# Last stage's attention: VectorE evicts the fourth turned head and takes its norm work in another order

### What is the reference?

```python
def _rmsnorm(x, g):
    return x * jax.lax.rsqrt(jnp.mean(x * x, axis=-1, keepdims=True) + EPS) * g

nx = _rmsnorm(X, g1)
Q = (nx @ Wq.T).reshape(B, S, H, dk).transpose(0, 2, 1, 3)      # H = 4, dk = 32
Kc = nx @ Wkc.T
Vc = nx @ Wvc.T
scores = jnp.einsum('bhsd,btd->bhst', Q, Kc) * scale
attn = jax.nn.softmax(scores, axis=-1)
out = jnp.einsum('bhst,btd->bhsd', attn, Vc)
out = out.transpose(0, 2, 1, 3).reshape(B, S, d) @ Wo.T
X = X + out
nx = _rmsnorm(X, g2)
logits = nx.reshape(-1, d) @ Wr.T + expert_bias
...
```

### Which lines change?

The fourth turned head (h = 3) is evicted by VectorE at the start of its step in place of ScalarE, with a semaphore of its own, `pt3`. The statistics of the next first norm come after the four maxima, the normalizing product comes ahead of the LDX statistics and of the first norm's scaling, and ScalarE waits for the second norm's transposes before it evicts `hT`. One semaphore that was used once in an earlier stage (`prep_b`) is merged with `prep`; that part is left out here.

```diff
@@ -1567,7 +1567,7 @@
         NRT = 22
         SLOTS_D = PAIRS * NE
         OVERLAP = {B + 2: (0, 2), B + 3: (2, 4), B + 4: (4, 6)}
-        SD = signals("z za qk_mm qk v_mm v s_mm mx:4 ex:8 ri rc pt_mm:4 pt:4 av ro rs at wo z1 lg_mm lg")
+        SD = signals("z za qk_mm qk v_mm v s_mm mx:4 ex:8 ri rc pt_mm:4 pt:3 pt3 av ro rs at wo z1 lg_mm lg")
         LD, LD2, LDX = norm_signals(0, ve=3), norm_signals(1, ve=3), norm_signals(2)
         SE = signals("h1 h3 th a c w2 sc", "moe_", batches=SLOTS_D)
         SF = signals("hh hl acc:8 z2 y x", "moe_", batches=PAIRS)
@@ -1599,7 +1599,10 @@
 
             def turned(b, h):
                 pe.wait_ge(SD["ex"], SD.n("ex", b * 8 + 2 * h + 2))
-                pe.wait_ge(SD["pt"], SD.n("pt", b * HD + h - 1))
+                if h == 1:
+                    pe.wait_ge(SD["pt3"], SD.n("pt3", b))
+                else:
+                    pe.wait_ge(SD["pt"], SD.n("pt", b * 3 + (0, 0, 1, 2)[h]))
                 for c in range(NT):
                     for t in range(NT):
                         ins = nc.tensor.transpose(banks[4 + h % 2][:, c * T + t * 128:c * T + (t + 1) * 128],
@@ -1607,7 +1610,8 @@
                 ins.then_inc(SD["pt_mm"], 1)
 
             def attended(b):
-                pe.wait_ge(SD["pt"], SD.n("pt", b * HD + HD))
+                pe.wait_ge(SD["pt"], SD.n("pt", b * 3 + 3))
+                pe.wait_ge(SD["pt3"], SD.n("pt3", b + 1))
                 pe.wait_ge(SD["v"], SD.n("v", b + 1))
                 pe.wait_ge(LD["h"], LD.n("h", b + 3))
                 pe.wait_ge(LD2["h"], LD2.n("h", b - 1))
@@ -1700,7 +1704,8 @@
                     pe.wait_ge(SE["c"], SE.n("c", g - 1))
                     pe.wait_ge(SE["sc"], SE.n("sc", g - 3))
                     if g < 4:
-                        pe.wait_ge(SD["pt"], SD.n("pt", B * HD))
+                        pe.wait_ge(SD["pt"], SD.n("pt", B * 3))
+                        pe.wait_ge(SD["pt3"], SD.n("pt3", B))
                     for t in range(2 * NT):
                         ins = nc.tensor.matmul(banks[4 + q][:, t * 128:(t + 1) * 128],
                                                hidd[:, q, t * 128:(t + 1) * 128], w2D[:, e, :],
@@ -1739,9 +1744,10 @@
                 a, s, o, c5 = i - 1, i - 2, i - 3, i - 5
                 if live(o):
                     turned(o, 2)
-                    turned(o, 3)
                 if live(a):
                     act.wait_ge(LD["tp"], LD.n("tp", a + 1))
+                    if live(c5):
+                        act.wait_ge(LD2["tp"], LD2.n("tp", c5 + 1))
                     act.wait_ge(SD["v_mm"], SD.n("v_mm", a - 1))
                     nc.scalar.activation(hT[:, a % 2, :], banks[6][:, 0:T], ACT.Copy, scale=col(PACK_D, pd, "g1"))\
                         .then_inc(LD["h"], 1)
@@ -1916,6 +1922,14 @@
             def step(i):
                 n, a, s, o, c4, c5 = i, i - 1, i - 2, i - 3, i - 4, i - 5
                 if live(o):
+                    dve.wait_ge(SD["pt_mm"], SD.n("pt_mm", o * HD + HD))
+                    dve.wait_ge(SD["av"], SD.n("av", o))
+                    if o == 0:
+                        dve.wait_ge(S["gl"], S.n("gl", 4 * B))
+                        dve.wait_ge(S["w2"], S.n("w2", 2 * B))
+                    nc.vector.tensor_copy(PTd[:, HD - 1, :, :],
+                                          banks[4 + (HD - 1) % 2][:, :].rearrange("p (c n) -> p c n", c=NT))\
+                        .then_inc(SD["pt3"], 1)
                     dve.wait_ge(SD["ex"], SD.n("ex", o * 8 + 8))
                     nc.vector.reciprocal(tiny_d[:, 2, o % 2, :], tiny_d[:, 1, o % 2, :]).then_inc(SD["ri"], 1)
                     dve.wait_ge(SD["ri"], SD.n("ri", o + 1))
@@ -1923,24 +1937,24 @@
                     sums = tiny_d[:, 2, o % 2, :].rearrange("p (h t) -> p t h", t=NT).unsqueeze(3)
                     nc.vector.tensor_copy(rcd[:, o % 2, :, :].rearrange("p t (h n) -> p t h n", h=HD),
                                           sums.to_broadcast([128, NT, HD, DH2])).then_inc(SD["rc"], 1)
+                if live(s):
+                    for h in range(HD):
+                        maxima(s, h)
                 if live(i + 1):
                     dve.wait_ge(SD["z"], SD.n("z", i + 2))
                     norm_stats(dve, LD, 0, i + 1, (i + 1) % 2, Z)
-                if live(s):
-                    for h in range(HD):
-                        maxima(s, h)
-                if live(i + 4):
-                    dve.wait_ge(SCX["x"], SCX.n("x", i + 5))
-                    norm_stats(dve, LDX, 2, i + 4, (i + 4) % 2, X)
                 if live(c4):
                     norm_apply(dve, LD2, 1, c4, c4 % 2, Z, rms=True)
-                if live(n):
-                    norm_apply(dve, LD, 0, n, n % 2, Z, rms=True)
                 if live(o):
                     dve.wait_ge(SD["rs"], SD.n("rs", o + 1))
                     dve.wait_ge(SD["wo"], SD.n("wo", o))
                     nc.vector.tensor_tensor(out=atd, in0=banks[6][:, 0:T], in1=rsum, op=ALU.mult)\
                         .then_inc(SD["at"], 1)
+                if live(i + 4):
+                    dve.wait_ge(SCX["x"], SCX.n("x", i + 5))
+                    norm_stats(dve, LDX, 2, i + 4, (i + 4) % 2, X)
+                if live(n):
+                    norm_apply(dve, LD, 0, n, n % 2, Z, rms=True)
                 if live(a):
                     dve.wait_ge(SD["v_mm"], SD.n("v_mm", a + 1))
                     dve.wait_ge(SD["lg_mm"], SD.n("lg_mm", c5 + 1))

```

More of the change, by code:

```diff
@@ L224, in build @@
         modrow_stored = sem("modrow_stored")
-        prep, prep_b, prep_c, prep_d = sem("prep"), sem("prep_b"), sem("prep_c"), sem("prep_d")
+        prep, prep_c, prep_d = sem("prep"), sem("prep_c"), sem("prep_d")
         handles, left = {}, {}
@@ L873, in step @@
                             act.wait_ge(SB["s_mm"], SB.n("s_mm", a))
-                        act.wait_ge(prep_b, 1)
+                        act.wait_ge(prep, 2)
                         nc.scalar.activation(qk[:, own[a], 0, :], s_bank[a][:, 0:T], ACT.Identity, bias=bq_scaled,
@@ L1067, in early @@
                     nc.vector.tensor_scalar(bq_scaled, col(PACK_B, pb, "bq"), SCALE_B, None, ALU.mult)\
-                        .then_inc(prep_b, 1)
+                        .then_inc(prep, 1)
                     dve.wait_ge(SA["x"], SA.n("x", 2))
```

### Where does the old version spend its time?

The page is one execution under the profiler, slowest core; times in us unless marked ns, Lnnn a source line. Parts: engine busy times, 40 slices in busy tenths (PEclk is TensorE's granted clock), DMA queues, the critical chain, the costliest instruction groups (busy, mean ns, idle before and its releaser), DMA issues.

```text
span 1296.9 us, 25438 instructions
## 1 busy us (share of the span) xinstructions
PE 1183.4 (91%) x7753; PEld 983.8 (76%) x7753; DVE 1003.7 (77%) x2938; ACT 933.6 (72%) x2296; POOL 507.2 (39%) x671
## 2 busy tenths in 40 slices
PE   4999968999999999999689999999868998899997
PEld 2899866888888888888467788888666666778886
DVE  4788766777778777778589999999857887677675
ACT  1356425788888888899468788888738988566665
POOL 1355522233333333335443422222255651345555
PEclk7899979999999999999899999999979999999999
DMA  8000003121212222222100000000000000000000
GB/s 298 4 10 10 8 5 138 46 42 38 52 39 47 39 44 46 42 54 58 29 18 14 14 14 1 4 10 8 9 21 18 18 14 2 1 13 26 13 25 22
DMA packets 42614, 42.45 MB, mean 33 GB/s; under 512 B 4320, under 2 KB 41440, under 8 KB 42096
## 3 DMA queue, kind: packets, MB, share of 16 engines
q1 hardware_dynamic: 42480, 40.82, 12.5%
HBM read 38.48 MB, written 2.33 MB: 31 GB/s over the span
## 4 chain that ended last, share of the span: by engine, by line
PE 63%; DVE 12%; issue 12%; POOL 6%; ACT 5%; DMA 2%; POOLq 0%; SPq 0%; DVEq 0%; ACTq 0%
PE bank L263 13%; PE bank L264 12%; PE bank L265 12%; PE bank L1320 4%; PE bank L1705 4%; PE bank L1253 2%; POOL w_b L664 2%; DVE w_d L1843 2%; PE bank L1276 2%; PE bank L335 2%; PE bank L1265 2%; PE bank L1330 1%; ACT w_a L1725 1%; DVE w_d L1421 1%; POOL qk L670 1%
## 5 line engine op out<-in xcount | busy, mean ns | idle before, releaser
L1061 DVE TENSOR_TENSOR lo_b<-w_ab,hi_b 128x512 fp32r<-128x512 f32 x256 | 210.9, 832 | 87.9 <-ACT hi_b L929 87.6
L928 ACT ACTIVATE w_ab<-bank,pb 128x512 f32<-128x512 f32 x256 | 177.0, 692 | 52.9 <-PE bank L265 41.6
L929 ACT ACTIVATE hi_b<-bank,pb 128x512 fp32r<-128x512 f32 x256 | 175.9, 687 | 0.0
L1101 POOL TENSOR_TENSOR summed_b<-summed_b,w_b 128x512 f32<-128x512 f32 x56 | 92.1, 1645 | 184.8 <-DVE w_b L1054 184.5
L311 POOL TENSOR_TENSOR ve<-mv,epsilons 128x2 f32<-128x2 f32 x112 | 26.2, 234 | 271.3 <-DVE mv L294 271.1
L2060 POOL TENSOR_TENSOR w_a<-w_a 128x512 f32<-128x512 f32 x64 | 83.1, 1298 | 84.9 <-ACT w_a L1799 84.4
L263 PE MATMUL bank<-xp_hi,w_hi 128*128 128x512 f32 x256 | 113.7, 444 | 0.0
L263 PE MATMUL bank<-hi_b,w_hi 128*128 128x512 f32 x256 | 101.2, 395 | 1.5 <-DVE lo_b L1061 1.4
L265 PE MATMUL bank<-xp_hi,w_lo 128*128 128x512 f32 x256 | 100.7, 393 | 0.0
L264 PE MATMUL bank<-xp_lo,w_hi 128*128 128x512 f32 x256 | 100.6, 393 | 0.0
L265 PE MATMUL bank<-hi_b,w_lo 128*128 128x512 f32 x256 | 100.5, 393 | 0.0
(11 more groups left out here) (285 smaller groups left out, 3544.8 us busy)
## 6 DMA issues: line engine op xcount, KB each, us to landing
G_b<-gates SPq DMA_DIRECT2D x128, 128.0 KB, 4.0
pw<-in_pw SPq DMA_DIRECT2D x1, 4096.0 KB, 14.0
gate<-modrow SPq DMA_DIRECT2D x64, 64.0 KB, 2.9
modb<-modrow SPq DMA_DIRECT2D x32, 128.0 KB, 2.9
X<-in_x SPq DMA_DIRECT2D x4, 512.0 KB, 10.8
out<-X SPq DMA_DIRECT2D x8, 256.0 KB, 2.9
pd<-in_pd SPq DMA_DIRECT2D x1, 1993.0 KB, 10.1
pa<-in_pa SPq DMA_DIRECT2D x1, 1921.5 KB, 10.2
```

The costliest lines, as they stand in the source:

```text
L928: nc.scalar.activation(r_b[:, g % 3, :], h_banks[g % 3][:, :], ACT.Relu, bias=bias)
L929: nc.scalar.activation(hi_b[:, c % 4, :], h_banks[g % 3][:, :], ACT.Relu, bias=bias)\
L1061: nc.vector.tensor_tensor(out=lo_b[:, c % 4, :], in0=r_b[:, (m * CHUNKS + c) % 3, :], in1=hi_b[:, c % 4, :].bitcast(fp32), op=ALU.subtract)\
L1101: nc.gpsimd.tensor_tensor(out=summed_b[m % 2], in0=src, in1=gated_b[:, e % 2, :], op=ALU.add).then_inc(SBP["s"], 1)
```

### What were the times without the change?

| | before |
|---|---|
| time, median of 3 runs | 1296.98 us (1293.99 to 1298.8) |
| the profiled execution: time, span | 1298.81 us, 1296.9 us |
| PE busy | 1183.4 us (91%) |
| DVE busy | 1003.7 us (77%) |
| ACT busy | 933.6 us (72%) |
| POOL busy | 507.2 us (39%) |

### What happened to the run time?

Run time went up by 1.0%.

| | before | after |
|---|---|---|
| time, median | 1297.06 us (1293.99 to 1298.8) | 1309.36 us (1309.21 to 1315.94) |
| span of the profiled execution | 1296.9 us | 1307.6 us |
| DVE busy | 1003.7 us (77%) | 1013.4 us (78%) |
| ACT busy | 933.6 us (72%) | 924.6 us (71%) |
| residual add of the first batch to that of the last | 121.99 us | 133.39 us |

The change makes the kernel slower: the ratio after to before is 1.0100, with a 95% interval of 1.0073 to 1.0127. The last row comes from the two traces (986.12 to 1108.11 us, and 986.54 to 1119.93 us), so the loss lies in the stage that was touched: +11.40 us of residual adds, against +10.7 us of span and +12.3 us of median time. The 9.7 us that VectorE gained and the 9.0 us that ScalarE lost are about the 16 copies at 0.60 us.

A forecast was written before the change was run, and what follows sets the result against it. VectorE was taken to bound the last stage's attention: about 14 batches at 0.60 us give +8.4 us, ScalarE's relief may return about half a microsecond, so +8 us. Forecast 1305 us, range 1298 to 1310.

The forecast's parts named there:

- VectorE bounds the attention, ScalarE has slack: Last stage's attention: VectorE idles once in an 8.18 us batch; ScalarE's exponentials wait for its maxima in 13 of 16 batches.
- The copy costs 0.60 us of VectorE's time: Fourth head's eviction, moved from ScalarE to VectorE: estimated at 0.60 us a batch, from four maxima taking 2.45 us.
- The projection starts no earlier for the earlier normalization: Output projection: still waits for value and logit evictions, so 12.9 us of idle time before residual adds over 15 batches stays.
- The copy's term, 14 batches at 0.60 us or +8.4 us: Attention steps: VectorE sets the pace in about 14 batches, each 0.60 us longer, +8.4 us; the last two absorb the copy.
- The forecast of +8 us: Whole attention stage: +8.4 us for the copy, less about half a microsecond from ScalarE's relief; the expert stage starts later.
- The statistics only change places and cost what they did: Next batch's norm statistics on VectorE: moved within the same engine, at unchanged cost.

### Why the prediction had the direction and missed the size

**The main cause.** The change made the kernel 12.3 us slower (1297.06 to 1309.36 us), by two mechanisms of about the same size. VectorE, which sets the pace of the attention steps, got one more 128x512 copy out of PSUM a batch, and at the full clock most steps became 0.6 us longer (8.08 to 8.69 us). TensorE idled longer in them, up to 1.45 us at a stretch ahead of the output projection against 0.6 before, and in six steps its granted clock fell for a part of the step (it was 0.50 from 1042.65 to 1046.00 us); four of these took 10.01 to 10.07 us. With part of TensorE's wait filled by four transposes a batch done twice, the changed kernel took 1303.91 us at a clock of 1.00 in the attention steps, and the residual adds of the 16 batches spanned 127.43 us, against 133.39 us as changed and 121.99 us before: 5.96 us for the clock, 5.44 us for the rest. The same filling in the kernel before changed nothing (1297.37 us, ratio 0.9997), so the filling has no gain of its own.

**VectorE bounds the attention, ScalarE has slack: right in the steps at the full clock.** With the copy taken off it, ScalarE did not speed anything up in the regular steps; its wait for VectorE's maxima grew from 9.6 to 26.7 us. With the eviction alone moved and VectorE's order left as it was, the steps at a clock of 1.00 were 8.68 us.

**The copy costs 0.60 us of VectorE's time: right.** It lasts 0.69 us and the next instruction starts 0.60 us after it (1054.35 to 1054.95 us), and clean steps grew by 0.60 us. The Trainium skill, page "VectorE: DVE Perf Modes", section on the TRN2 errata for SBUF sources, gives a copy from PSUM to SBUF 120 cycles and, at one element a cycle, one for each element at 0.96 GHz, an estimate of 0.66 us for 512 elements; the trace has 0.69 for its duration and 0.60 for its share of a busy engine.

**The projection starts no earlier for the earlier normalization: right.** The forecast was that it would still wait for the evictions of values and logits. VectorE's idle time ahead of the residual add was 12.9 us over 15 batches before and 13.5 us after. The projection shares a bank with values and logits, and TensorE waited for the logit eviction ahead of it in 12 batches, up to 1.4 us.

**The copy's term, 14 batches at 0.60 us or +8.4 us: too much.** At the full clock the change costs 5.44 us between the residual adds of the first and the last batch. Of its 15 steps, nine pay about 0.5 us or more (0.48 to 0.99), 5.6 us together, and the other six nothing in sum. One of those had waits that I did not take out of the sum. In the kernel before, this late step reads (L1843 the maxima, L1942 the normalizing product, L1948 the eviction of the values):

```profile
1070.26 2.48 DVE L1843 TENSOR_REDUCE w_d<-bank 128x2 f32<-128x512 f32 x4 [0.22 <-PE bank L1595]
...
1073.71 0.42 DVE L1942 TENSOR_TENSOR w_a<-bank,w_a 128x256 f32<-128x256 f32 x1 [0.19 <-ACT w_a L1764]
1074.42 0.23 DVE L1948 COPY vt<-bank 128x64 f32<-128x64 f32 x1 [0.29 <-PE bank L1658]
```

That is 0.70 us of VectorE waiting for TensorE and ScalarE in one step. In the kernel after, the same three (L1849, L1951, L1962) stand without a wait, and that step went from 8.46 to 8.06 us, copy included. It took both halves of the change: with the same filling, this step was 8.66 us with the copy moved alone, 8.61 us with the order changed alone, and 8.11 us with both.

```profile
1080.20 2.48 DVE L1849 TENSOR_REDUCE w_d<-bank 128x2 f32<-128x512 f32 x4
...
1083.65 0.42 DVE L1951 TENSOR_TENSOR w_a<-bank,w_a 128x256 f32<-128x256 f32 x1
...
1084.39 0.21 DVE L1962 COPY vt<-bank 128x64 f32<-128x64 f32 x1
```

**TensorE left out of the sum: the step that failed.** The forecast of +8 us took every matmul at the duration it had before. It had TensorE's wait for the logit eviction in front of it and read it only as proof that the projection would not move; that a longer step gives TensorE more idle time, and that its clock can then fall, was put at nothing without a reason. It is +5.96 us, half of the outcome. The copy's term was 3 us too large, so the two misses partly cancel, and the time, 1309.36 us, lies 4.4 us above the 1305 that was forecast. That it still lies inside the stated range of 1298 to 1310 us is luck: the forecast's own +8 us with the clock's +5.96 us makes 1311 us.

**"The statistics only change places and cost what they did": wrong, though it hid behind the copy.** With VectorE's new order alone and the copy left on ScalarE the kernel took 1306.19 us, +0.83% (+0.49 to +1.17%). Behind the maxima the statistics lie on a loop of both engines (logit eviction, projection, transposes, scores, maxima), which then takes 8.43 us against the 8.08 us of a step before, and TensorE idles 1.2 us a step ahead of the projection. A large part of that loss is again the clock: with part of the wait filled, the reordered kernel took 1299.36 us (-0.14 to +0.33%) with the same 8.43 us steps, and two steps of 10.06 us became 8.43. What the longer loop costs by itself shows in the traces (125.64 us between the first and last residual add, against 123.36 in the kernel before with the same filling), and is too small to tell from nothing in the times. In the whole change VectorE's own 8.69 us is longer than the loop's 8.43, so the two prices overlap; the order alone cost 0.83%, the copy alone 1.08%, both together 1.00%.

**What stays open.** Why the clock fell in some steps and not in others of the same make (10.06 us and 8.69 us steps stand side by side) is not shown; what is shown is that between 995 and 1060 us it fell in all three kernels with longer steps and in none of them once more TensorE work stood in the wait. Idle time alone does not sort them: with the copy moved alone TensorE idled 0.91 us in a step of 8.68 us (7.77 busy) and the clock fell in others of the same make, while with both halves and the filling it idled 1.01 us (8.69 less 7.68) and the clock stayed at 1.00. Whether the new order gains a little once the copy is on VectorE (127.43 us with it against 130.47 us without, between residual adds and with the filling) was not settled by the times.

### What carries over to other kernels?

Before work is moved to the engine that sets the pace, add to the price of the move what the longer step does to TensorE: its idle time grows (here from 0.60 us a step, 8.09 less 7.49, to 1.45 us, 8.69 less 7.24), and part of its matmuls may then run at half the clock and come onto the path. An instruction that costs no time in itself can still cost when it is moved: look for what runs beside it, and whether its new place is on a loop that goes through another engine. To tell a clock loss from a scheduling loss, do some work whose repetition changes no value twice in TensorE's longest wait, and do the same in the kernel before as a control.

### What did the runs show of the hardware that was not expected?

TensorE's clock fell in steps in which it never waited longer than 1.45 us at a stretch: the wait was 1.45 us ahead of the stretch at 0.50 in the changed kernel, and 0.77 us in the kernel with the eviction alone moved (the projection took 1.04 us there against 0.68). It fell in three steps in a row of the changed kernel and then in single ones. In the kernel before, with waits of 0.5 to 0.6 us in the same place, it was 1.00 from 995 to 1060 us.

But the length of the wait does not decide. Of these waits ahead of the output projection (start us, duration us, engine, line, what, idle before), the first is of the kernel before, the second of the changed one, the third of the changed one with the filling, and the fourth of the one with the eviction alone moved:

```profile
1042.48 0.68 PE L1669 MATMUL bank<-pd,w_a 128*128 128x128 f32 x4 [0.51 <-DVE w_a L1953]
...
1060.68 0.68 PE L1673 MATMUL bank<-pd,w_a 128*128 128x128 f32 x4 [1.45 <-DVE w_a L1967]
...
1016.58 0.68 PE L1674 MATMUL bank<-pd,w_a 128*128 128x128 f32 x4 [1.01 <-DVE w_a L1968]
...
1019.12 1.04 PE L1673 MATMUL bank<-pd,w_a 128*128 128x128 f32 x4 [0.77 <-DVE w_a L1967]
```

Behind the second the clock was 1.00 in the whole step that followed, though the wait is as long as the one ahead of the fall; behind the third it was 1.00 too; with the fourth, shorter than both, it fell.

More work made a kernel faster: with 64 extra transposes the changed kernel took 1303.91 us in place of 1309.36.
